# First row normalisation of a graph network: statistics instructions and ScalarE in place of whole VectorE passes

### What is the reference?

```python
def _layernorm(x, axis=-1, eps=1e-05):
    m = jnp.mean(x, axis=axis, keepdims=True)
    v = jnp.var(x, axis=axis, keepdims=True)
    return (x - m) / jnp.sqrt(v + eps)
...
    edge_index = jnp.stack([src, dst])
    h = jnp.maximum(_layernorm(x, axis=-1), 0.0)
    x = x + _L0_gnn_ref(h, edge_index, ...)     # encoder, 5 x (h @ w, segment sum, GRU), decoder
    h = jnp.maximum(_layernorm(x, axis=-1), 0.0)
    x = x + _L1_gnn_ref(h, weight, bias, src, dst, edge_type_8)
```

### What does the change do?

The row statistics are made with one `bn_stats` and one `bn_aggr` per tile on VectorE; ScalarE takes the root of all 49 variances at once, VectorE makes the scale and the shift of each row, and ScalarE applies them in 49 instructions of 128 x 128, reading `x1` and writing `x`. TensorE waits for the tiles of each group in place of the whole. The small buffers lie in the unused half of the counts window, where the squares were.

```diff
@@ -68,7 +68,7 @@
 
 
 
-NORM_STEPS = 6
+NORM_STEPS = 3
 KEY_STEPS = 18
 REACH_STEP, TOP_STEP, SCALE_STEPS = 4, 5, 9
 THROUGH_STEP, PLACE_STEP = 4, 9
@@ -499,52 +499,51 @@
     return [list(range(g, min(g + 4, TILES))) for g in range(0, TILES, 4)]
 
 
-def norm_buffers(nc, ctx, name, squares):
-
-    def sb(what, shape):
-        return ctx.enter_context(nc.sbuf_tensor(f"{name}_{what}", shape, F32))
+def norm_buffers(nc, ctx, name, at):
+
 
     def sem(what):
         return ctx.enter_context(nc.semaphore(f"{name}_{what}"))
 
-    return {"squares": squares, "mean": sb("mean", [P, TILES]),
-            "var": sb("var", [P, TILES]), "std": sb("std", [P, TILES]), "scale": sb("scale", [P, TILES]),
-            "eps": sb("eps", [P, 1]), "step": Count(sem("norm_step")), "rooted": sem("rooted")}
-
-
-def norm_first(nc, dve, given, x, n):
+    return {"stats": at[:, :6 * TILES].rearrange("p (k c) -> p k c", c=6),
+            "moments": at[:, 6 * TILES:8 * TILES].rearrange("p (k c) -> p k c", c=2),
+            "std": at[:, 8 * TILES:9 * TILES], "scale": at[:, 9 * TILES:10 * TILES], "shift": at[:, 10 * TILES:11 * TILES],
+            "eps": at[:, 11 * TILES:11 * TILES + 1],
+            "eps_set": sem("eps_set"), "stats_done": sem("stats_done"), "moments_done": sem("moments_done"),
+            "rooted": sem("rooted"), "step": Count(sem("norm_step"))}
+
+
+def norm_statistics(nc, dve, given, n):
+
 
     v, step = nc.vector, n["step"]
-    AX = mybir.AxisListType.X
 
     def done(ins):
         ins.then_inc(*step.add())
         dve.wait_ge(step.sem, step.value)
 
-    done(v.memset(n["eps"][:], 1e-5))
-    done(v.tensor_reduce(n["mean"][:], given, AX, ALU.add))
-    done(v.tensor_scalar(n["mean"][:], n["mean"][:], 1.0 / FEAT, None, ALU.mult))
-    done(v.tensor_tensor(x, given, n["mean"][:].unsqueeze(2).broadcast_to([P, TILES, FEAT]), ALU.subtract))
-    done(v.tensor_tensor(n["squares"], x, x, ALU.mult))
-    done(v.tensor_reduce(n["var"][:], n["squares"], AX, ALU.add))
+    v.memset(n["eps"], 1e-5).then_inc(n["eps_set"], 1)
+    for k in range(TILES):
+        v.bn_stats(n["stats"][:, k, :], given[:, k, :]).then_inc(n["stats_done"], 1)
+    for k in range(TILES):
+        dve.wait_ge(n["stats_done"], k + 1)
+        v.bn_aggr(n["moments"][:, k, :], n["stats"][:, k, :]).then_inc(n["moments_done"], 1)
+    dve.wait_ge(n["rooted"], 1)
+    done(v.reciprocal(n["scale"], n["std"]))
+    done(v.tensor_tensor(n["shift"], n["moments"][:, :, 0], n["scale"], ALU.mult))
+    done(v.tensor_scalar(n["shift"], n["shift"], -1.0, None, ALU.mult))
     assert step.value == NORM_STEPS
 
 
-def norm_middle(nc, act, n):
-
+def norm_apply(nc, act, given, x, n, normed):
+
+    act.wait_ge(n["eps_set"], 1)
+    act.wait_ge(n["moments_done"], TILES)
+    nc.scalar.activation(n["std"], n["moments"][:, :, 1], ACT.Sqrt, bias=n["eps"]).then_inc(n["rooted"], 1)
     act.wait_ge(n["step"].sem, NORM_STEPS)
-    nc.scalar.activation(n["std"][:], n["var"][:], ACT.Sqrt, bias=n["eps"][:, 0:1],
-                         scale=1.0 / FEAT).then_inc(n["rooted"], 1)
-
-
-def norm_last(nc, dve, x, n, normed):
-
-    v, step = nc.vector, n["step"]
-    dve.wait_ge(n["rooted"], 1)
-    v.reciprocal(n["scale"][:], n["std"][:]).then_inc(*step.add())
-    dve.wait_ge(step.sem, step.value)
-    v.tensor_tensor(x, x, n["scale"][:].unsqueeze(2).broadcast_to([P, TILES, FEAT]),
-                    ALU.mult).then_inc(normed, 1)
+    for k in range(TILES):
+        nc.scalar.activation(x[:, k, :], given[:, k, :], ACT.Identity, bias=n["shift"][:, k:k + 1],
+                             scale=n["scale"][:, k:k + 1]).then_inc(normed, 1)
 
 
 def describe_edges(nc, mem, dram):
@@ -778,13 +777,12 @@
         counts = sb("counts_window", [P, TILES, WIN], F16)
         both = counts[:].rearrange("p k c -> p (k c)").bitcast(F32)
         x = both[:, :TILES * FEAT].rearrange("p (k f) -> p k f", f=FEAT)
-        squares = both[:, TILES * FEAT:].rearrange("p (k f) -> p k f", f=FEAT)
         parts = [sb(f"m_parts_{n}", [P, TILES, 2, FEAT], F16) for n in range(2)]
         window = {name: sb(name, [P, WIN], F32) for name in ("sums", "gate_r", "gate_z", "candidate", "difference", "h_fresh")}
         sums, gate_r, gate_z, new, diff, fresh = (window[n] for n in ("sums", "gate_r", "gate_z", "candidate", "difference", "h_fresh"))
         sums_b = sb("sums_b", [P, WIN], F32)
         gate_bias = sb("gate_bias", [P, 2], F32)
-        norm = norm_buffers(nc, ctx, "encoder", squares)
+        norm = norm_buffers(nc, ctx, "encoder", both[:, TILES * FEAT:])
 
 
         ones_mat = sb("ones_matrix", [P, P], F32)
@@ -996,10 +994,10 @@
                 if t == STEPS - 1:
                     pe.wait_ge(joined_out, 1)
                 mm(psum[:, 4 + t % 4, :3 * FEAT], w("conv", t), w.wide("wih", 0, 3 * FEAT), start=True, stop=True).then_inc(joined, 1)
-            pe.wait_ge(normed, 1)
             for g, tiles in enumerate(groups()):
                 if g >= 2:
                     pe.wait_ge(lifted, g - 1)
+                pe.wait_ge(normed, tiles[-1] + 1)
                 for i, k in enumerate(tiles):
                     last = nc.tensor.transpose(psum[:, g % 2, i * P:(i + 1) * P], x[:, k, :], ident[:])
                 last.then_inc(turned, 1)
@@ -1240,7 +1238,8 @@
             for t in range(STEPS):
                 act.wait_ge(joined, t + 1)
                 A(into_gates[:, t, :], psum[:, 4 + t % 4, :3 * FEAT], ACT.Copy).then_inc(joined_out, 1)
-            norm_middle(nc, act, norm)
+            act.wait_ge(x_in, 16)
+            norm_apply(nc, act, mem["x1"][:], x, norm, normed)
             for g, tiles in enumerate(groups()):
                 act.wait_ge(turned, g + 1)
                 A(h[:, tiles[0] * P:(tiles[-1] + 1) * P], psum[:, g % 2, :len(tiles) * P], ACT.Relu).then_inc(lifted, 1)
@@ -1365,8 +1364,7 @@
             v.memset(ones_mat[:], 1.0).then_inc(consts, 1)
             v.tensor_tensor(gate_bias[:], w.wide("bih", 0, 2), w.wide("bhh", 0, 2), ALU.add).then_inc(consts, 1)
             dve.wait_ge(x_in, 16)
-            norm_first(nc, dve, mem["x1"][:], x, norm)
-            norm_last(nc, dve, x, norm, normed)
+            norm_statistics(nc, dve, mem["x1"][:], norm)
 
 
             def sdone(ins):
```

### What did one profiled run look like?

How to read it: one execution, slowest core, us unless ns; L and a number is a source line. 1 busy time by engine, 2 the same in 40 slices (tenths; PEclk the granted TensorE clock), 3 DMA queues, 4 the chain that set the end, 5 groups by cost and what they waited for, 6 DMA issues and landing times. The chain is left out here.

```text
span 5933.1 us, 31226 instructions
## 1 busy us (share of the span) xinstructions
PE 2149.2 (36%) x9792; PEld 1092.0 (18%) x9792; DVE 1892.6 (32%) x3515; ACT 362.5 (6%) x562; POOL 3075.5 (52%) x3203
## 2 busy tenths in 40 slices
PE   0113532302233546789999999800000000000000
PEld 0113531101111222344444444400000000000000
DVE  9999962100000001122111122522322222232232
ACT  0100001100000000012111122100000000000000
POOL 0005777777777777700000000077777777777776
PEclk9655556656666777999999999955555555555555
DMA  9400000101111323446777766433333333333332
GB/s 413 186 0 18 0 0 22 44 0 47 51 54 58 105 90 116 131 110 200 247 233 237 233 219 220 189 101 101 101 108 101 101 106 103 101 102 108 101 101 92
DMA packets 511498, 689.85 MB, mean 116 GB/s; under 512 B 107429, under 2 KB 450726, under 8 KB 498198
## 3 DMA queue, kind: packets, MB, share of 16 engines
q1 hardware_dynamic: 409398, 581.66, 28.5%
q0 software_dynamic: 101984, 106.70, 6.9%
HBM read 470.95 MB, written 217.20 MB: 116 GB/s over the span
## 5 line engine op out<-in xcount | busy, mean ns | idle before, releaser
L1576 POOL DMA_INDIRECT gathered<-scratch_table,table_index x1568 | 1489.9, 950 | 1818.4 <-ACTq L1537 1318.0
L121 POOL DMA_INDIRECT scratch_counts<-cells x1568 | 1528.1, 975 | 512.6 <-issue 508.9
L1619 DVE SCALAR_TENSOR_TENSOR best<-best,cap_slots,gathered 128x128 f32<-128x128 f32 x1568 | 554.9, 354 | 1376.3 <-DMA gathered<-scratch_table,table_index 1324.1
L1151 PE MATMUL banks<-counts_window,m_parts 128*128 128x512 f16 (+1 forms) x2548 | 584.0, 393 | 873.3 <-DMA counts_window<-scratch_counts 853.9
L1044 PE MATMUL banks<-counts_window,m_parts 128*128 128x512 f16 (+1 forms) x3822 | 798.1, 368 | 5.4 <-DMA counts_window<-scratch_counts 3.8
L1655 PE MATMUL banks<-identity,all_through_spread 128*128 128x128 f32 x1 | 0.4, 448 | 1986.6 <-DVE all_through_spread L1630 1986.6
L1425 DVE SCALAR_TENSOR_TENSOR difference<-banks,packed,gate_r 128x512 f32<-128x512 f32 (+1 forms) x65 | 46.8, 720 | 1765.9 <-ACT gate_z L1281 1765.8
L1151 PEld LDWEIGHTS banks<-counts_window,m_parts 128*128 128x128 f16 x2548 | 251.9, 103 | 1200.8 <-issue 923.1
L1044 PEld LDWEIGHTS banks<-counts_window,m_parts 128*128 128x128 f16 x3822 | 363.1, 98 | 435.4 <-issue 38.8
L1655 PEld LDWEIGHTS banks<-identity,all_through_spread 128*128 128x128 f32 x1 | 0.2, 183 | 1986.7 <-issue 1986.7
L593 POOL IOTA iota_row<- 128x128 f32 x1 | 0.2, 242 | 481.4 <-POOLq L357 481.4
(11 more groups left out here) (241 smaller groups left out, 1859.0 us busy)
## 6 DMA issues: line engine op xcount, KB each, us to landing
counts_window<-scratch_counts SPq DMA_DIRECT2D x48, 3200.0 KB, 11.6
counts_window<-scratch_counts SPq DMA_DIRECT2D x48, 3072.0 KB, 11.3
scratch_maxima<-best SPq DMA_DIRECT2D x98, 1024.0 KB, 4.0
scratch_counts<-zeros SPq DMA_DIRECT2D x13, 6272.0 KB, 51.1
counts_window<-scratch_counts SPq DMA_DIRECT2D x55, 512.0 KB, 5.9
scratch_counts<-cells POOLq DMA_INDIRECT x1568
scratch_table<-counts_window SPq DMA_DIRECT2D x49, 512.0 KB, 2.6
gathered<-scratch_table,table_index POOLq DMA_INDIRECT x1568
```

Of the source, the lines that this page charges most:

```text
L121: nc.gpsimd.indirect_dma_start(out=dram["counts"], out_offset=bass.IndirectOffsetOnAxis(ap=indices[:, s, j:j + 1], axis=0), in_=counts[:, ...
L1151: last = mm(bank, source[:, k, i, :], counts[:, at_, :width], start=(is_first and n == 0 and i == 0), stop=(is_last and n == len(places) - ...
L1576: nc.gpsimd.indirect_dma_start(out=rows[:, slot, j, :], out_offset=None, in_=dram["table"], in_offset=bass.IndirectOffsetOnAxis(ap=mem["ta ...
L1619: v.scalar_tensor_tensor(out=best[:, slot, j, :], in0=before, scalar=cap_slots[:, slot, j:j + 1], in1=rows[:, slot, j, :], op0=ALU.min, op ...
```

### How long did it take before?

| what | value |
|---|---|
| time, median of 3 runs (lowest to highest) | 5935.37 us (5934.02 to 5936.37) |
| the profiled execution's own time | 5934.81 us |
| its span | 5933.1 us |
| PE (TensorE) busy | 2149.2 us, 36% |
| DVE (VectorE) busy | 1892.6 us, 32% |
| ACT (ScalarE) busy | 362.5 us, 6% |
| POOL (GpSimd) busy | 3075.5 us, 52% |
| POOL, scatter of the counts (line 121), 1,568 instructions | 1528.1 us busy, 512.6 us idle before them, of which 508.9 us "issue" |

### Faster or slower?

Change in run time: -0.32%.

| | median (lowest to highest) |
|---|---|
| before, 8 runs beside the changed kernel | 5934.17 us (5931.53 to 5936.37) |
| changed, 8 runs | 5917.27 us (5912.34 to 5919.73) |
| ratio | 0.9968, 95% interval 0.9959 to 0.9977 |

The medians differ by 16.9 us, 0.28% of the time; the interval of the ratio allows 0.23 to 0.41%. The forecast was 5918.5 us.

What follows compares the result with a forecast made beforehand. The prediction took GpSimd's indirect scatters to bound the kernel where the change acts. Removing three passes that held them up saves 17.5 us: 5935.4 - 17.5 = about 5918 us; predicted 5918.5 us, between 5913 and 5929.

Steps and rivals of the forecast that it cites:

- GpSimd's scatters bound this part: Around the normalisation GpSimd's indirect scatters set the time; the loading queue waited 934.0 us for them in 19 waits.
- GpSimd never pauses in between: GpSimd issues scatters of about 0.96 us with 0.30 us of its own between them, pausing for nothing else.
- passes with two inputs in SBUF hold a scatter and reductions of one tensor do not: In the normalisation three two-tensor VectorE passes stretch scatters to 7.42, 6.43 and 6.52 us; reductions leave them at 0.96 us.
- the 49 statistics leave GpSimd alone: The statistics read one tensor, cost VectorE 10.8 us in the second normalisation, and were assumed not to disturb GpSimd.
- the rival with a chance in the forecast: Statistics block GpSimd like two-tensor passes; 10.8 of 17.5 us come back, 5929 us or above; within 0.2% had chance 0.19.
- the scatters come 17.5 us earlier and the later steps shift along: All scatters behind the normalisation come 17.5 us earlier; last windows, TensorE work and gathers behind them shift along.
- everything behind moves as one: Behind the normalisation, window loads, TensorE work and gathers shift along with the scatters, by 17.5 us.

### Why was the prediction right?

The main cause: before the change three whole passes of VectorE, each with two inputs in SBUF (the subtraction, the square, which takes the same tensor twice, and the scaling), each held up one of GpSimd's indirect scatters; and GpSimd's run of 1,568 scatters set when the count windows could be loaded. In the changed kernel no pass of this kind is left, 33 scatters in place of 19 leave GpSimd between 960 and 1000 us, and the kernel takes 16.9 us less. With three such passes put back on idle VectorE, off the chain and with their results unused, it took 5936.7 us again, as before (ratio 0.9999, 0.9990 to 1.0008).

- **That GpSimd's scatters bound this part: right.** SyncE's queue, which loads the count windows, had waited 934.0 us for landed scatters and now waits 919.4 us. With the normalisation made 20 us longer by three idle reductions, but no scatter held, the kernel took 5917.9 us, as the changed one. A shorter chain is therefore not where the gain came from. That GpSimd never pauses in between, as the forecast had it, is not so: 14 gaps of 1.7 to 5.4 us lie between scatters of the kernel before, 38.9 us in all. The changed kernel has 14 too, and no run shows what they wait for.
- **That passes with two inputs in SBUF hold a scatter and reductions of one tensor do not: right.** Whole reductions and the statistics left all scatters at 0.95 to 0.96 us; every whole pass with two such inputs, in the kernel before and in two variants, eight in all, held exactly one, for 6.4 to 7.4 us. The reductions and the statistics also write far less than the passes, but that is not the difference: an earlier group of 98 VectorE instructions, each writing 128 x 2048 values from one input in PSUM (TensorE's result memory, `banks`) and one in SBUF, held none. The 261 scatters between 513.5 and 845 us, beside these, lasted 0.95 to 0.97 us.

```profile
L660 DVE TENSOR_TENSOR one_hot_low<-banks,dst_low 128x2048 bf16<-128x2048 f32 x98 | 223.2, 2277 | 0.0
```

The Trainium skill ("SBUF — State Buffer", section "Who interferes with whom") says that a VectorE instruction with two SBUF inputs contends with a GpSimd instruction that reads SBUF, and one with at most one input there, outside its two-port modes, does not. The trace agrees for a scatter whose offsets and data lie in SBUF, with those numbers.
- **That the 49 statistics leave GpSimd alone: right.** This was the rival with a chance in the forecast: had they held it, 10.8 us would have come back. They took 9.6 us of VectorE's time with no scatter longer than 0.96 us beside them.
- **That the scatters come 17.5 us earlier and the later steps shift along: right, its closeness in part luck.** 17.5 us were summed from the three held scatters. From the first scatter's start to the last one's it took 2039.6 us before and 2024.7 us now, 14.9 us less: GpSimd's gaps between scatters were 1.7 us longer in the second execution, and its other durations added some 1 us more. The other variants follow the same order: 2041.6 us with three passes put back, 2035.5 with two, 2025.6 with the idle reductions alone. Behind the last scatter the five profiled executions took 3395.9 to 3404.1 us, with no such order, so single executions differ by several us for reasons that no run shows. That the median came out within 1.2 us of the forecast is closer than the sum could promise.
- **That everything behind moves as one: not for the first window, and without harm.** Its load was issued 18.7 us earlier (at 1068.9 in place of 1087.6 us), but TensorE started on its counts only 11.3 us earlier. Before, it waited for the counts; now they are there and it waits for the encoder's result, which VectorE splits into parts (`m_parts`). The two lines are from before and after the change:

```profile
1100.05 1.44 PE L1151 MATMUL banks<-counts_window,m_parts 128*128 128x512 f16 x3 [9.71 <-DMA counts_window<-scratch_counts]
```

```profile
1088.74 1.89 PE L1149 MATMUL banks<-counts_window,m_parts 128*128 128x512 f16 x4 [0.85 <-DVE m_parts L1402]
```

The second window waits for scatters in both kernels, and there the shift is whole: TensorE starts at 1328.88 in place of 1347.35 us, 18.5 us earlier.
- **That the two halves of the change have different prices,** which the forecast had not split: with the statistics alone, and the rows scaled and shifted by two passes on VectorE, the kernel took 5930.7 us. Most of the gain belongs to the application on ScalarE. Its 49 instructions take 18.95 us, longer than VectorE's two passes (13.4 us); but no scatter beside them lasts longer than 0.96 us.

### What carries over to other kernels?

An engine off the critical path can still cost time by holding up another. Where GpSimd issues indirect DMAs one behind the other and sets the pace, look in the timeline for scatters that last far longer than the rest while a VectorE instruction runs. Their excess over the usual duration estimates what moving that instruction to ScalarE, or to a form beside which the trace shows undisturbed scatters, gives back: 17.5 us of excess here, 16.9 us gained. A busy share does not show it, since the held time counts as busy.

### What did the runs show of the hardware?

Each whole pass with two inputs in SBUF cost GpSimd one scatter, never two, in eight passes of eight, whether its result was used or not: the held scatter of 968.15 us ended at 975.57, that is 0.83 us behind the end of the pass (968.05 + 6.69 = 974.74), although the next pass of this kind had started at 974.77. No cost to VectorE shows: such passes took 6.69 us, and so did the reductions, beside which no scatter was held.

One input alone does not make an instruction harmless. In an earlier stage, which both kernels share, VectorE's `tensor_scalar` and cast instructions over 128 x 1568 values have one input, in SBUF, and take 0.95 to 0.98 us. Beside them five scatters took 1.29 to 1.75 us; one of them, from the kernel before, ended 0.83 us behind the instruction too:

```profile
504.72 0.98 DVE L639 TENSOR_SCALAR cap<-cap 128x1568 f32<-128x1568 f32 x1
505.11 1.42 POOL L121 DMA_INDIRECT scratch_counts<-cells  x1 [0.30 <-issue]
```

The reductions and the statistics are the one-input forms that the runs show to hold no scatter.
